# RWKV token mixing moved from two TensorE products to VectorE and one product

### What is the reference?

```
x = x + 0.5 * ffn0(layernorm(x));  x = x + rwkv(layernorm(x));  x = x + 0.5 * ffn0(layernorm(x)); ...
rwkv(x):
    shifted = concatenate([zeros_like(x[:, :1, :]), x[:, :-1, :]], axis=1)
    xk = x * time_mix_k + shifted * (1.0 - time_mix_k)      # xv, xr alike
    k, v, r = xk @ Wk.T, xv @ Wv.T, sigmoid(xr @ Wr.T)
    out = (r * wkv(k, v, time_decay, time_first)) @ Wo.T    # wkv is a scan over the tokens
```

### What does the change do?

ScalarE's scaled weights (`rw_w`) and the three columns `1 - time_mix` are gone. VectorE computes the difference of tokens and shifted tokens, and from it, with one instruction for each, the mixed tokens xk (in halves), xv and xr, into buffers that are free at that time. TensorE projects them with the plain weights, one product for each half. k waits for its mixed half, v and r for theirs. All five strings of turns are new, over the whole program. One wait in the routing moves to where its value is first read.

```diff
 TURNS = {
     "pe":
-        "b c b2 a b7 e b2 e a e a c3 e a d2 a c a c a2 c2 d c e c a2 d2 a e a2 c d a2 d a c a d a d a e a2 d a4 d a3 d2 "
...
+        "b3 a b7 e b2 e a c e c a c a c d2 e a c2 a c2 a c d a e c a d a2 d a2 d c a3 d c e a d a4 d2 e a2 d a2 d a d "
...
             def rwkv(b):
-                def project(name, i, j, to):
-                    mm(to[:], rw_w[:, 2 * j, :], xT_of(b, i * HALF, HALF), start=True, stop=False)
-                    yield
-                    mm(to[:], rw_w[:, 2 * j + 1, :], xnT[:, b, i * HALF:(i + 1) * HALF], start=False, stop=True)\
-                        .then_inc(RW_PE[b].sem, 1)
+                def project(i, j, mixed, to):
+                    mm(to[:], sq[:, M_MIX + j * P:M_MIX + (j + 1) * P], mixed[:, i * HALF:(i + 1) * HALF],
+                       start=True, stop=True).then_inc(RW_PE[b].sem, 1)
...
-                    after(NM_ACT[b], 1, f"xnT{i}")
-                    yield from project("k", i, 0, take(CB[b] + i, RW_DVE[b], 0, "e2"))
+                    after(RW_MIX[b], 0, f"k{i}")
+                    project(i, 0, xk, take(CB[b] + i, RW_DVE[b], 0, "e2"))
...
-            def rwkv_weights():
-                for j in range(3):
-                    yield
...
-                    run(rw_w[:, 2 * j, :], w, ACT.Copy, RW_W, scale=colv[:, MIX + j:MIX + j + 1])
-                    run(rw_w[:, 2 * j + 1, :], w, ACT.Copy, RW_W, scale=rw_v[:, j:j + 1])
...
+            def rwkv_mixed(b):
+                def step(ins):
+                    ins.then_inc(RW_MIX[b].sem, 1)
+
+                def blend(out, part, c):
+                    step(V.scalar_tensor_tensor(out[:, part], rw_t[:, part], colv[:, MIX + c:MIX + c + 1], xnT[:, b, part],
+                                                ALU.mult, ALU.add))
+
+                xk, xv, xr = rw_bb[:, 1:1 + S], rw_aa[:, 1:1 + S], zT[:, b, :]
+                for i in range(NH):
+                    part = slice(i * HALF, (i + 1) * HALF)
+                    yield
+                    after(NM_ACT[b], 1, f"xnT{i}")
+                    if i == 0:
+                        after(SETUP, 0, "sel")
+                        if b:
+                            after(RW_DVE[b - 1], 0, "num")
+                    step(V.tensor_tensor(rw_t[:, part], xT_of(b, i * HALF, HALF), xnT[:, b, part], ALU.subtract))
+                    after(RW_MIX[b], 0, f"d{i}")
+                    blend(xk, part, 0)
+                yield
+                blend(xv, slice(0, S), 1)
+                yield
+                blend(xr, slice(0, S), 2)
...
             def rwkv(b):
+                yield from rwkv_mixed(b)
                 yield
                 yield from rwkv_exponents(b)
```

More of the change, by code:

```diff
@@ L250, in build_block @@
         rw_t = carve(S)
-        rw_w = carve(6, P)
-        rw_v = carve(5)
+        rw_v = carve(2)
         start = rw_ex.rearrange("p a b -> p (a b)")
@@ L332, in build_block @@
         st_ys = [sem(f"st_ys{i}") for i in range(RING // 2)]
-        RW_SET = Steps(sem("rw_set"), [f"omm{i}" for i in range(3)] + ["neg", "pp0", "aa0", "bb0"])
-        RW_W = Steps(sem("rw_w"), [f"w{i}" for i in range(6)])
+        RW_SET = Steps(sem("rw_set"), ["neg", "pp0", "aa0", "bb0"])
+        RW_MIX = [Steps(sem(f"rw_mix{b}"), ["d0", "k0", "d1", "k1", "v", "r"]) for b in range(NB)]
         RW_EXP = Steps(sem("rw_exp"), ["exp"])
@@ L654, in rwkv @@
                     if i == 0:
-                        after(RW_W, 0, "w5")
-                    after(NM_ACT[b], 1, f"xnT{i}")
-                    yield from project("k", i, 0, take(CB[b] + i, RW_DVE[b], 0, "e2"))
+                        pe.wait_ge(ld_sq, 16)
+                    after(RW_MIX[b], 0, f"k{i}")
+                    project(i, 0, xk, take(CB[b] + i, RW_DVE[b], 0, "e2"))
                 for i in range(NH):
@@ L660, in rwkv @@
                     if i == 0:
+                        after(RW_MIX[b], 0, "v")
                         after(RT_DVE[1 - b], b, "out")
@@ L663, in rwkv @@
                             after(FOLD_ACT, 0, f"e{E - 1}")
-                    yield from project("v", i, 1, bank[CB[1 - b] + i])
+                    project(i, 1, xv, bank[CB[1 - b] + i])
                 for i in range(NH):
                     yield
-                    yield from project("r", i, 2, take(CB[b] + i, RW_ACT[b], 0, f"th{i}"))
+                    if i == 0:
+                        after(RW_MIX[b], 0, "r")
+                    project(i, 2, xr, take(CB[b] + i, RW_ACT[b], 0, f"th{i}"))
                 for i in range(NH):
@@ L973, in _ @@
             act.wait_ge(ld_const, 16 * 2)
-            nc.scalar.activation(rw_v[:, 3:4], colv[:, DECAY:DECAY + 1], ACT.Exp).then_inc(RW_EXP.sem, 1)
-            weave(TURNS["act"], silus(), beside(0), beside(1), copies_w(), copies_x(), copies_y(), rwkv_weights(), retention_tables())
+            nc.scalar.activation(rw_v[:, 0:1], colv[:, DECAY:DECAY + 1], ACT.Exp).then_inc(RW_EXP.sem, 1)
+            weave(TURNS["act"], silus(), beside(0), beside(1), copies_w(), copies_x(), copies_y(), retention_tables())
         @block.gpsimd
@@ L1035, in rwkv_setup @@
                 pool.wait_ge(ld_const, 16 * 2)
-                for j in range(3):
-                    step(nc.gpsimd.tensor_scalar(rw_v[:, j:j + 1], colv[:, MIX + j:MIX + j + 1], -1.0, 1.0, ALU.mult, ALU.add))
                 after(RW_EXP, 0, "exp")
-                step(nc.gpsimd.tensor_scalar(rw_v[:, 4:5], rw_v[:, 3:4], -1.0, None, ALU.mult))
+                step(nc.gpsimd.tensor_scalar(rw_v[:, 1:2], rw_v[:, 0:1], -1.0, None, ALU.mult))
                 for buf, value in ((rw_pp, -1e30), (rw_aa, 0.0), (rw_bb, 0.0)):
@@ L1178, in route @@
                     step(V.scalar_tensor_tensor(pick[:, b, s, :], so_far[:, b, :], 1.0, is_top[:, b, :], ALU.is_equal, ALU.mult))
-                    after(R, v, f"pick{s}")
                     if s == 0:
+                        after(R, v, f"pick{s}")
                         step(V.scalar_tensor_tensor(lg[:, b, 1, :], pick[:, b, 0, :], BELOW, lg[:, b, 0, :], ALU.mult, ALU.add))
@@ L1183, in route @@
                 yield
+                after(R, v, f"pick{K - 1}")
                 step(V.tensor_tensor(by_tile(sel[:, b, :]), heads(pick[:, b, 0, :], NT, E), heads(pick[:, b, 1, :], NT, E), ALU.add))
@@ L1292, in rwkv_exponents @@
                 step = rwkv_step(b)
-                w, u = rw_v[:, 4:5], colv[:, FIRST:FIRST + 1]
+                w, u = rw_v[:, 1:2], colv[:, FIRST:FIRST + 1]
                 e1b, e2b, e1, e2 = (rw_ex[:, a, :] for a in range(4))
```

### What does the profiler show before the change?

The page is one execution under the profiler, slowest core; times in us unless marked ns, Lnnn a source line. Parts: engine busy times, 40 slices in busy tenths (PEclk is TensorE's granted clock), DMA queues, the critical chain, the costliest instruction groups (busy, mean ns, idle before and its releaser), DMA issues.

```text
span 806.6 us, 12941 instructions
## 1 busy us (share of the span) xinstructions
PE 625.4 (78%) x4180; PEld 533.8 (66%) x4180; DVE 388.1 (48%) x1056; ACT 343.0 (43%) x667; POOL 387.5 (48%) x400
## 2 busy tenths in 40 slices
PE   2487987899488786886967975899958999966782
PEld 2387776588376685775866965665833668865772
DVE  6542124697649671443240404189687985410202
ACT  2334554665157352362645642522321224633351
POOL 1545755464544336456456454463202276466632
PEclk9988997999589898698898997999968999979887
DMA  9542123111311113122042013110030011212203
GB/s 339 191 159 38 35 64 64 29 34 54 85 30 30 27 51 95 34 63 47 27 108 56 26 42 82 33 38 13 18 85 15 16 40 35 59 40 83 65 25 114
DMA packets 45119, 50.19 MB, mean 62 GB/s; under 512 B 14456, under 2 KB 36344, under 8 KB 45056
## 3 DMA queue, kind: packets, MB, share of 16 engines
q0 software_dynamic: 11776, 24.14, 12.2%
q1 hardware_dynamic: 33280, 25.23, 9.9%
HBM read 32.04 MB, written 17.29 MB: 61 GB/s over the span
## 4 chain that ended last, share of the span: by engine, by line
PE 45%; another core or an unknown queue 11%; DVE 8%; issue 6%; ACT 5%; DMA 2%; POOL 2%; ACTq 1%; DVEq 0%; SPq 0%; POOLq 0%
PE bank L612 13%; PE bank L599 9%; PE bank L592 7%; PE pair L700 5%; PE pair L732 3%; DMA xs<-tokens_in,idx_in 2%; ACT w_up L831 2%; PE bank L573 1%; DVE hT L1252 1%; PE pair L536 1%; PE pair L526 1%; ACT hT L852 1%; POOL tokens_out L1086 1%; PE bank L615 1%
## 5 line engine op out<-in xcount | busy, mean ns | idle before, releaser
L1086 POOL DMA_INDIRECT tokens_out<-ys,idx_out x184 | 189.0, 1027 | 234.7 <-ACT ys L899 190.4
L1076 POOL DMA_INDIRECT xs<-tokens_in,idx_in x184 | 188.6, 1025 | 161.8 <-PE bank L573 54.4
L612 PE MATMUL bank<-w,hT 128*128 x1288 | 189.5, 293 | 50.8 <-ACT hT L852 21.0
L612 PEld LDWEIGHTS bank<-w,hT 128*128 128x128 f32 x1288 | 173.2, 206 | 67.3 <-issue 66.5
L592 PE MATMUL bank<-xT_kept,w_up 128*128 128x128 f32 x1104 | 171.1, 305 | 48.7 <-ACT gate L849 14.3
L592 PEld LDWEIGHTS bank<-xT_kept,w_up 128*128 128x128 f32 x1104 | 155.2, 215 | 66.3 <-issue 34.0
L831 ACT ACTIVATE w_up<-w 128x728 f32 (+1 forms) x184 | 129.3, 719 | 42.3 <-DVE owner L1232 18.6
L1252 DVE TENSOR_TENSOR hT<-gate,bank 128x384 f32<-128x384 f32 x92 | 50.8, 552 | 167.2 <-PE bank L592 72.9
L599 PE MATMUL bank<-xT_kept,w_up 128*128 128x128 f32 x736 | 107.5, 296 | 16.7 <-ACT xT_kept L841 6.2
L599 PEld LDWEIGHTS bank<-xT_kept,w_up 128*128 128x128 f32 x736 | 98.0, 207 | 24.6 <-issue 14.7
L852 ACT ACTIVATE hT<-bank 128x512 f32<-128x512 f32 x92 | 54.5, 595 | 109.0 <-PE bank L599 50.0
(11 more groups left out here) (169 smaller groups left out, 621.2 us busy)
## 6 DMA issues: line engine op xcount, KB each, us to landing
yg<-tokens_out SPq DMA_DIRECT2D x64, 128.0 KB
w<-in_w SPq DMA_DIRECT2D x8, 536.0 KB, 8.3
w<-in_w SPq DMA_DIRECT2D x8, 512.0 KB
xs<-tokens_in,idx_in POOLq DMA_INDIRECT x184
tokens_out<-ys,idx_out POOLq DMA_INDIRECT x184
tokens_in<-xn SPq DMA_DIRECT2D x8, 256.0 KB
tokens_in<-xn SPq DMA_DIRECT2D x8, 254.0 KB
out<-x SPq DMA_DIRECT2D x8, 128.0 KB
```

The source lines that it names most:

```text
L612: last = mm(y, hT[0:n_f, n % 2, c * P:(c + 1) * P], w_of(k, e, WD[k] + c * P, P, n_f), start=(c == 0), stop=(k == 0 and c == CH[k] - 1))
L1076: pool.indirect_dma_start(xs[:, j % RING, :], None, xn_dram[KIND[f]][b], tile_rows(idx_in, b, j))\
L1086: pool.indirect_dma_start(ys_dram[b], tile_rows(idx_out, b, j), ys[:, j % RING, :], None)\
```

### How long did it take before?

| | |
|---|---|
| median of 3 runs | 814.87 us (810.06 to 815.69) |
| the profiled execution: its own time | 808.43 us |
| the profiled execution: span, mean granted TensorE clock | 806.6 us, 0.893 |
| TensorE matmul (PE), weight load (PEld) busy | 625.4 us (78%), 533.8 us |
| VectorE (DVE) busy | 388.1 us (48%) |
| ScalarE (ACT), GpSimd (POOL) busy | 343.0 us, 387.5 us |
| chain that ended last, by engine | PE 45%, DVE 8%, ACT 5%, unknown queue 11% |

### What was predicted before the run?

The prediction took VectorE's RWKV chain as what the next pass waits for. It summed 3 + 1 us of delay for the two sequences less 6 us of FFN gain, about -2 us, to 812 us, between 800 and 823.

### Faster or slower?

The edit cost 2.1% of the run time.

The kernel with the change takes 833.21 us (median of 10 runs, 823.42 to 835.9); the kernel before takes 814.95 us beside it (10 runs, 810.06 to 818.67). The ratio is 1.0214, with a 95% interval of 1.0176 to 1.0251: slower by about 18 us.

A forecast was written before the change was run, and what follows sets the result against it.

The forecast's parts named there:

- TensorE saves twelve products of 0.86 us, 10.3 us.: In the RWKV projections, TensorE loses twelve of twenty-four products, 10.3 us of its time, 5.2 us for each sequence.
- VectorE pays 5.3 us for each sequence, 10.7 us in all.: In RWKV's mixing, VectorE gains two differences, two half blends and two full blends for each sequence: 5.3 us, 10.7 in all.
- The mixing fits into VectorE's waits for TensorE, of 4.03 and 2.02 us, so the scan can begin at about the old time.: Ahead of the first scan, the halves of the difference and of xk fit into VectorE's idle 4.03 and 2.02 us.
- RWKV ends 2 to 3 us later for the first sequence and 0 to 2 us for the second.: On VectorE's RWKV chain, the two full blends, 2.6 us, do not all fit; counted as 3 + 1 us later.
- TensorE's relief gives the FFN passes 3 us for each sequence.: In each RWKV, the other sequence's FFN pass gets 5 us of TensorE time earlier; 3 us counted as gain, 6 in all.
- The new order can move waits by some us either way: Over the whole program, the new order of turns can move waits by some us in either direction; not in the sum.
- The strongest way to the other side: Blends ahead of scans and FFN gating products slow both streams 5.3 us per sequence, about 824 us; slower by over 1%: 0.24.

### Why was the prediction wrong?

The forecast was 812 us, between 800 and 823, most likely no change; the kernel takes 833.21 us against 814.95 (ratio 1.0214, interval 1.0176 to 1.0251).

**The main cause is the new order of the turns, not the mixing.** The change brought new arithmetic and a new order of the instructions on every engine, and the two were run apart. The old arithmetic, with its scaled weights and two products, put into the change's order took 820.92 us against 805.2 (ratio 1.0196, interval 1.012 to 1.0273). The mixing with one product, put into the old order, took 807.76 us against the same 805.2 (1.0038, interval 1.0001 to 1.0075). The order was split at the end of the first RWKV as well, with the new arithmetic throughout: new only behind that point gave 1.0113 (1.0051 to 1.0174), new only ahead of it 1.0183 (1.0126 to 1.024). So the turns ahead of that point cost most, and those behind it are only just clear of nothing when the mixing's 0.4% is taken off.

Point by point:

- *TensorE saves twelve products of 0.86 us, 10.3 us.* The products went, at that price, and in the old order TensorE was busy for 616.7 us instead of 625.4, at a clock of 0.895 against 0.893. In the change it was busy for 633.5 us in one trace and 623.4 in another. The mean clock was 0.870 and 0.888, and from 164 to 190 us TensorE did 119 matmuls instead of 191, as its FFN work waited three times for ScalarE (2.07, 2.60 and 1.93 us).
- *VectorE pays 5.3 us for each sequence, 10.7 us in all.* Right in the main: the instructions sum to 5.35 us in the first RWKV, and the busy time grew by 9.4 us in the change and by 10.0 in the old order.
- *The mixing fits into VectorE's waits for TensorE, of 4.03 and 2.02 us, so the scan can begin at about the old time.* The longer of these waits ended with ScalarE's gate, not with TensorE. The step holds in the old order: the first scan began at 152.6 us against 150.8. In the change it began at 157.1, as the mixing began only at 150.82. VectorE's new list has a gating product of the FFN, which waited 2.04 us for ScalarE's gate, ahead of the norm's scaling; before, the scaling stood ahead of it. This place in the list doesn't explain the whole delay: the kernel with the same turns up to the end of the first RWKV, and the old ones behind it, began that scan at 153.0.
- *RWKV ends 2 to 3 us later for the first sequence and 0 to 2 us for the second.* With the mixing in the old order, the ends came 1.2 us later and at the same time (188.6 and 280.1 us, against 187.4 and 280.1). In the change they came 15.5 us and 11.4 us later.
- *TensorE's relief gives the FFN passes 3 us for each sequence.* No time shows it: in the old order, where the arithmetic is alone, TensorE was busy for 8.7 us less and the kernel was 0.4% slower, not faster. In a single trace that kernel stood 5.0 us ahead of the one before at the sixth of its eight routings (447.5 against 452.5 us) and 2.1 us at the end, which the medians don't confirm. With the relief the forecast's sum came to 2 us faster; this arithmetic by itself measured 2.6 us slower (807.76 - 805.2).
- *The new order can move waits by some us either way*, with no term in the sum. **This is the step that failed.** The order by itself measured 15.7 us (820.92 - 805.2) with the arithmetic of before, more than all other terms together.
- *The strongest way to the other side: the mixing's blends, ahead of the scans and of the FFN's gating products, slow both streams by 5.3 us at each sequence, to 824 us.* The direction came, but not by this: the blends are ahead of the scans in the kernel with the old order too, and all of the new arithmetic cost it 0.4%.

How an order alone can cost 15 us is seen, in part, in the waits. Each engine works through one list, and an instruction that waits holds up whatever stands behind it, of either sequence. Between the two exponentials of the first RWKV the new order puts a weight copy and a gate of the FFN. ScalarE loads its function table at each change, 1.28 us each time, with two loads more than before, and the next gate stands behind a weight copy that waits 2.83 us for TensorE. VectorE's gating product waits for that gate (1.43 us), with RWKV's own work behind it. The Trainium skill, "ScalarE: Activation LUTs", section "What ACT_TABLE_LOAD costs", gives about 1283 ns for the load and adds a drain of about 1380 ns. The trace agrees on the load; the drain isn't seen here, as the load began at 164.81 us where the activation before it ended at 164.79, and the next activation began at 166.10, 0.01 us after the load. With the exponentials put side by side the extra loads went, and first scan to end of RWKV took 39.8 us instead of 45.9 (36.6 before); of that difference, 0.5 to 6 us belong to these turns, since two other kernels with the change's turns in that stretch took 40.3 and 42.0. The whole kernel then still took 832.29 us against 817.76, a ratio of 1.02. So this is one place of several, and not the cause of the whole.

Another place is behind the last retention, where nothing of the arithmetic changed. From its last scan to the next norm it took 18.8 us in all three kernels with the old order there, and 26.4 to 27.8 us in those with the new one. A part of this is made good, as the new order reaches that scan sooner: from the routing before to the routing behind, the new order takes 98.6 to 100.6 us and the old 94.2 to 98.0. In the change, ScalarE's weight copy waits 9.11 us, `hT` stands behind it, TensorE waits 6.43 us for `hT`, and retention's products stand behind that. From the first sequence's end of RWKV to the second's the new order is faster (86.3 to 89.0 us against 91.5 to 93.2), so it isn't worse everywhere; it loses more than it wins.

Open: the stretches of each kernel come from single traces that scatter by some us (and the trace of the kernel with old turns first is of its longest run), so the loss isn't divided up among the turns. With the new turns only up to the end of the first RWKV, the trace was 8.5 us behind the kernel before at the routing after it and 16.3 us at the end, so about half of that loss appears later, under the old turns; what carries it there isn't shown. What holds back the signal in waits that the trace puts down to "remote" isn't settled either. And the new order's length of the first RWKV was 40.3, 42.0, 45.9 and 46.0 us in four traces of three kernels; why the change itself has the longest isn't explained.

### What carries over to other kernels?

When a change brings new arithmetic and a new order of instructions, take the two apart first: the old arithmetic in the new order and the new arithmetic in the old order are two runs, and here they gave 1.96% and 0.38%. With engines that each work through one list for two streams, an order isn't a small unknown to be left out of the sum: look which instructions stand behind one that waits for another engine, and give the order a term and a wider range. Saved time on an engine isn't yet saved time of the kernel: here TensorE's busy time fell by 8.7 us in the old order, and the kernel wasn't faster.

### What did the runs show of the hardware that was not expected?

TensorE's waits cost it twice. Timeline of TensorE after, in the first RWKV:

```profile
164.69 0.83 PE L610 MATMUL bank<-w,hT 128*128 x6
...
170.66 0.91 PE L590 MATMUL bank<-xT_kept,w_up 128*128 128x128 f32 x6 [2.07 <-ACT gate L849]
174.17 1.65 PE L610 MATMUL bank<-w,hT 128*128 x6 [2.60 <-ACT ys L889]
```

After two idle times of 2.07 and 2.60 us six products of the same kind took 1.65 us instead of 0.83, at the lower of the clock's two levels (1.2 GHz instead of 2.4). Windows of the change in the same stretch:

```profile
170.00:174.00 4.00, 0.91 (x6) 0.74 (x6) 4.00 (x4) 3.96 (x6) 0.00 (x0) 0.99 0.00 0
174.00:178.00 4.00, 3.83 (x21) 3.84 (x22) 4.00 (x5) 1.17 (x3) 2.86 (x2) 0.59 0.05 16
```

TensorE was busy for 0.91 of 4 us, and in the next 4 us it was granted 0.59. Before, it was busy throughout from 170 to 178 us and had 1.00. The second trace of the change shows the same: 1.65 us after waits of 2.09 and 2.61 us. So here a late partner also took speed away from the engine that waited.

Waits that end by "remote", a signal whose sender the trace doesn't name, are a large part: 14% of the chain after and 11% before. Their total on one engine doesn't tell the orders apart: VectorE's gating products waited so for 21.5 us before, 31.3 us with the mixing in the old order, and 32.5 and 23.9 us in the two traces of the change. One place does: after the last retention the three kernels with the old order there have none where those with the new one do, and VectorE's wait is 5.87 us for TensorE in the old order and 8.61 to 8.81 us for "remote" in the new one.

Start times also depend on more than the list: the change, the kernel with its exponentials together and the kernel with the new turns only up to the end of the first RWKV have the same turns up to the first exponential, and yet their first scans began at 157.1 (156.9 in the second trace), 153.6 and 153.0 us. What differs isn't known. Differences of 3 us at one place of one trace were therefore not taken as evidence here.
